# Cross-attention with a shifted band: the band's reads issued by GpSimd instead of SyncE

### What does this kernel compute?

```python
hq = (q @ Wq).reshape(Bq, Lq, D_K, N_HEADS)
attn = jnp.einsum('bidn,bjdn->bijn', hq, hk)
idx = Lq - 1 - jnp.arange(Lq)[:, None] + jnp.arange(Lk)[None, :]
b_full = jnp.einsum('bidn,jdn->bijn', hq, head_r)
attn = attn + jnp.take_along_axis(b_full, idx[None, :, :, None], axis=2)
...
attn = jax.nn.softmax(attn / jnp.sqrt(D_MODEL), axis=2)
out = jnp.einsum('bijn,bjdn->bidn', attn, hv)
```

### What was edited?

The function `rd_step` moves from SyncE's program to GpSimd's, with its waits and its two transfers unchanged, and the step `rd` moves from SyncE's list of steps to GpSimd's. Its place in the common order of steps stays as it is.

```diff
@@ SyncE
-                def rd_step(t):
-                    for k in range(NH // BQ):
-                        u = unit_of(t, k)
-                        sp.wait_ge(band_out[u % BR], 16 * (u // BR + 1))
-                    if t >= SLOTS:
-                        sp.wait_ge(pt_done, 3 * (t - SLOTS + 1))
-                    else:
-                        sp.wait_ge(u_ready, 1)
-                    for h in range(2):
-                        src = skew[t][ROWS * h:ROWS * h + ROWS]
-                        rows = bass.AP(src.tensor, src.offset + ROWS - 1, [[NH * WIN - 1, ROWS], [WIN, NH], [1, J]])
-                        sp.dma_start(s_heads(t)[ROWS * h:ROWS * h + ROWS], rows).then_inc(pos_in[t % SLOTS], 16)
-
-                do = {"ub": ub_step, "vi": vi_step, "bd": bd_step, "rd": rd_step}
+                do = {"ub": ub_step, "vi": vi_step, "bd": bd_step}
@@ GpSimd
+                def rd_step(t):
+                    for k in range(NH // BQ):
+                        u = unit_of(t, k)
+                        pool.wait_ge(band_out[u % BR], 16 * (u // BR + 1))
+                    if t >= SLOTS:
+                        pool.wait_ge(pt_done, 3 * (t - SLOTS + 1))
+                    else:
+                        pool.wait_ge(u_ready, 1)
+                    for h in range(2):
+                        src = skew[t][ROWS * h:ROWS * h + ROWS]
+                        rows = bass.AP(src.tensor, src.offset + ROWS - 1, [[NH * WIN - 1, ROWS], [WIN, NH], [1, J]])
+                        pool.dma_start(s_heads(t)[ROWS * h:ROWS * h + ROWS], rows).then_inc(pos_in[t % SLOTS], 16)
...
-                do = {"pre": pre, "mx": mx_step, "nm": nm_step, "xb": xb_step, "sp": sp_step, "rn": rn_step}
+                do = {"pre": pre, "rd": rd_step, "mx": mx_step, "nm": nm_step, "xb": xb_step, "sp": sp_step, "rn": rn_step}
```

### Where does the old version spend its time?

One profiled execution on the slowest core, in us unless ns is written; L12 is line 12 of the kernel. 1 busy time (PEld: TensorE's weight loads), 2 busy tenths in 40 slices (PEclk: granted clock), 3 DMA queues, 4 the chain that ended last, 5 costly groups with the idle time before them and its releaser, 6 DMA issues.

```text
span 448.1 us, 8416 instructions
## 1 busy us (share of the span) xinstructions
PE 382.8 (85%) x3024; PEld 277.9 (62%) x3034; DVE 290.7 (65%) x863; ACT 228.0 (51%) x435; POOL 118.7 (26%) x92
## 2 busy tenths in 40 slices
PE   8988899549899999968867986779978699999996
PEld 6776453214457566556643863659955488789896
DVE  1588224315749786896888798968688766454454
ACT  1435564406547655565564756874246765553421
POOL 0130000002726677244331484420242110021000
PEclk9989999859999999988988689899989989999999
DMA  8707361949999599376504000000000000000000
GB/s 269 271 12 208 122 240 72 203 170 184 232 294 232 141 190 239 136 201 98 93 1 170 20 0 0 3 0 1 1 1 23 0 3 1 1 23 2 1 23 25
DMA packets 58262, 43.78 MB, mean 98 GB/s; under 512 B 36710, under 2 KB 47470, under 8 KB 57965
## 3 DMA queue, kind: packets, MB, share of 16 engines
q1 hardware_dynamic: 51352, 39.01, 33.6%
q10 hardware_dynamic: 6869, 4.23, 3.2%
HBM read 21.28 MB, written 21.92 MB: 96 GB/s over the span
## 4 chain that ended last, share of the span: by engine, by line
PE 66%; DVE 14%; ACT 7%; issue 5%; POOL 2%; ACTq 2%; SPq 2%; DMA 2%; DVEq 0%
PE ps L1178 13%; PE ps L1017 9%; PE ps L991 6%; PE ps L1055 6%; PE ps L975 3%; PE ps L970 3%; PE ps L1161 3%; PE ps L1039 3%; PE ps L1163 2%; PE ps L1162 2%; PE ps L1019 2%; PE ps L923 2%; ACT RP L615 2%; SPq L345 2%; DVE RM L807 1%
## 5 line engine op out<-in xcount | busy, mean ns | idle before, releaser
L427 POOL TENSOR_TENSOR RS<-RS,mx 128x1232 f32<-128x1232 f32 x16 | 36.1, 2256 | 122.6 <-DVE mx L731 122.6
L615 ACT ACTIVATE RP<-ps,RL 128x512 f32<-128x512 f32 x64 | 43.5, 687 | 45.3 <-PE ps L1163 45.0
L1178 PEld LDWEIGHTS ps<-RE,RP 128*128 128x128 f32 x512 | 62.3, 197 | 4.6 <-issue 2.0
L1178 PE MATMUL ps<-RE,RP 128*128 128x128 f32 x512 | 64.1, 281 | 0.8 <-ACT RP L615 0.8
L889 DVE SCALAR_TENSOR_TENSOR x<-ps,RL,x 128x128 f32<-128x128 f32 x128 | 36.0, 345 | 43.3 <-PE ps L1178 41.7
L1017 PE MATMUL ps<-keysA,qT 128*128 128x512 f32 (+1 forms) x96 | 48.5, 589 | 9.1 <-DMA mov<-RT 8.7
L725 DVE TENSOR_TENSOR RS<-ps,RS 128x512 f32<-128x512 f32 (+1 forms) x48 | 26.8, 583 | 33.3 <-PE ps L1019 33.0
L991 PE MATMUL ps<-RP 64*64 64x140 f32 x1024 | 41.5, 290 | 7.0 <-ACT RP L506 2.9
L991 PEld LDWEIGHTS ps<-RP 64*64 64x64 f32 x1024 | 29.6, 133 | 26.7 <-issue 23.4
L431 POOL TENSOR_TENSOR RS<-RS,fac 128x1232 f32<-128x1232 f32 x16 | 36.0, 2249 | 24.9 <-DVE fac L741 24.1
L1055 PEld LDWEIGHTS ps<-outV,RT 128*128 128x128 f32 (+1 forms) x320 | 40.3, 204 | 2.5 <-issue 1.9
(11 more groups left out here) (152 smaller groups left out, 713.1 us busy)
## 6 DMA issues: line engine op xcount, KB each, us to landing
skew_scratch<-RP SPq DMA_DIRECT2D x64, 280.0 KB, 3.4
RS<-skew_scratch SPq DMA_DIRECT2D x32, 308.0 KB, 5.6
vo_scratch<-RW ACTq DMA_DIRECT2D x1, 2464.0 KB
outV<-vo_scratch SPq DMA_DIRECT2D x4, 576.0 KB, 5.7
x<-in_x SPq DMA_DIRECT2D x4, 256.0 KB, 9.1
RE<-in_ew SPq DMA_DIRECT2D x1, 1024.0 KB, 4.9
RP<-in_ew SPq DMA_DIRECT2D x1, 1024.0 KB, 7.0
out<-x SPq DMA_DIRECT2D x4, 256.0 KB, 2.3
```

The lines of the kernel that those rows point to most:

```text
L427: nc.gpsimd.tensor_tensor(s_heads(t), s_heads(t), wide(mx, t), ALU.subtract).then_inc(sm_sub, 1)
L615: nc.scalar.activation(ehT[:, k, :], ps[:, e1_bank(g, k), :], ACT.Silu, bias=eb1[:, k:k + 1]).then_inc(eh_done, 1)
L1178: last = nc.tensor.matmul(ps[:, e2_bank(g, e), D * k:D * k + D], ehT[:, 2 * e + i, P * k:P * k + P], ew2[:, 2 * e + i, :], start=(i == 0), ...
```

### What were the times without the change?

| | before |
|---|---|
| median of 3 runs | 447.77 us (445.76 to 450.26) |
| profiled execution, and its span | 449.9 us, 448.1 us |
| mean granted TensorE clock | 0.943 |
| TensorE busy | 382.8 us (85%) |
| VectorE busy | 290.7 us (65%) |
| ScalarE busy | 228.0 us (51%) |
| GpSimd busy | 118.7 us (26%) |
| TensorE's share of the chain that ended last | 66% |
| band writes: issues, KB each, us to landing | 64, 280.0, 3.4 |
| band reads: issues, KB each, us to landing | 32, 308.0, 5.6 |

### Faster or slower?

Slower: a run takes 4.8% more time than it did.

The changed kernel takes 470.29 us in the median of 4 runs (468.53 to 471.91), against 448.96 us for the kernel before in runs beside it. The ratio is 1.0485, with a 95% interval of 1.0413 to 1.0558: slower by 21.3 us. Medians and ratios here are of fast runs: one run of 640.94 us at a granted clock of 0.552, of the kernel with only tiles 14 and 15 read by GpSimd, is left out, and so are two of 458.79 and 460.40 us of the kernel in which three tiles are read at other places.

The account below looks back on a forecast made before the run. The prediction took TensorE to bound the stretch from first to tenth maximum subtraction, with 29.35 us spare on GpSimd. Eighteen issues at 3.7 us take 67 us, growing it by 38 us: 447.8 + 38 is about 486 us, range 449 to 545.

Parts of the forecast that it names:

- later there is room, so I add nothing there: After the tenth maximum subtraction: GpSimd has room, so nothing is added to the 447.8 + 38 us.
- the price of an issue: GpSimd's cost per read issue: 3.7 us, if each of 1,024 pieces costs two columns at 1.83 ns; 18 take 67 us.
- the prediction's own test: First to tenth maximum subtraction: 18 issues fit only if one costs GpSimd at most 29.35 / 18 = 1.63 us.
- the mechanism that the prediction named: In GpSimd's order, reads stand between softmax subtractions and multiplications that exponentials and transposes need; the stretch grows by 38 us.
- TensorE bounds the stretch: First to tenth maximum subtraction: TensorE is busy for 65.75 of 68.76 us, GpSimd for 39.41 us.
- Freeing SyncE is worth little: Taking 32 issues of 0.666 us off SyncE ends little waiting; its reads were held up only 8.6 us.
- The prediction's way to a faster kernel: Issues cost no more than on SyncE, reads land before additions: 446 us; chances 0.07 faster by over 1%, 0.16 within 1%.

### Why the prediction got the direction right and the size for a wrong reason

The prediction was 486 us (449 to 545), slower; the kernel took 470.29 us, slower by 4.85%. The direction and the range held. Two steps of the sum did not, and that the time still fell into the range was luck: the prediction charged GpSimd's issue time to the first ten tiles, where at the measured price there was room for it, and nothing to the later tiles, where more than half of the loss lay.

Below, "from tile 6 to tile 9" means from the start of GpSimd's maximum subtraction of tile 6 to that of tile 9.

**The main cause.** The change put each read at a new place in an engine's order, and 11.6 of the 20.4 us between the profiled spans come from two tiles. GpSimd could issue the reads of tiles 14 and 15 only behind the subtraction of tile 13 and two norm steps, at 237.8 and 249.8 us, where SyncE had issued its last reads by 213 us. VectorE then waited 12.4 us for them, TensorE's next score products for VectorE, and the time from the subtraction of tile 13 to that of tile 14 grew from 17.9 to 29.5 us. With those two reads moved forward in GpSimd's own order the kernel took 460.0 us instead of 470.3. With only those two on GpSimd it took 459.1 us against 448.8 us. With every read on SyncE, but those two held to the same place by waits, it took 459.5 us against 448.0 us. So for this part it is the place and not the engine.

**Step that failed: "later there is room, so I add nothing there".** GpSimd had room late in the attention, as the prediction said: from the tenth subtraction to 249.5 us it was busy for 30.08 of 77.45 us before the change. But room is not what an in-order engine needs. A read that wants nothing but to be issued waits for everything written ahead of it: that of tile 14 was issued at 237.77 us, right after a 2.25 us subtraction, and at 216.12 us when it stood earlier in the same engine's order. The prediction had the order of the steps in front of it and counted issues instead of asking when each would start. The Trainium skill, "PSUM — Partial Sum Buffer", section "Engine vs sequencer instructions", calls the queues of ScalarE, VectorE and GpSimd "strict FIFO"; these two times agree.

**Step that failed: the price of an issue.** The prediction put it at 3.7 us, two columns' time for each of 1,024 pieces. From that, and from the 29.35 us that GpSimd had to spare between the first maximum subtraction and the tenth, it took a growth of 38 us in that stretch. Measured, an issue costs GpSimd 0.82 us. Eighteen of them are 14.8 us, inside the 29.35 us, so by the prediction's own test this stretch should have lost nothing. The Trainium skill, "DMA: Bandwidth & Descriptors" (the page that the prediction calls "DMA engines"), section "Anatomy of one DMA — SWDGE (gpsimd) path", says that many descriptors can be emitted before their cost shows up; the 0.82 us for 1,024 pieces is in line with that, though every read here has the same size, so no run shows where such a cost would begin.

**The stretch lost 8.2 us all the same**, in two halves, and neither is the sum of the issues. From tile 6 to tile 9 it lost 4.1 us: the issues for tiles 8 to 11, 6.56 us with a 1.1 us wait, stood ahead of subtractions and multiplications, and the subtraction of tile 7 started 2.5 us after its maximum was ready, where before the change GpSimd had stood waiting for it. With these four tiles given back to SyncE (and tiles 6, 14 and 15 read at better places) that part took 19.61 us, exactly the time of the kernel before, and the whole kernel 451.97 us. So the mechanism that the prediction named, reads in front of softmax steps, is real, but it bites where GpSimd has no gap and not on the average of a stretch in which it has 29 us. Giving the four reads back takes away their issue time and their place at once, so here the runs do not tell one from the other. A second link is seen in the traces and was not isolated: two of VectorE's factor steps ran beside GpSimd's delayed steps and took 2.78 and 1.97 us, against 0.34 and 0.35 us before the change. With two of the four reads given back it was not enough: the next reads crowded the same engine, and the kernel took 455.96 us.

From tile 3 to tile 6 it lost 4.1 us, on the other side of the change. GpSimd issued the read of tile 6 nine microseconds earlier than SyncE had, among the loads of the value matrix, and TensorE waited 3.2 us for those. Its first product with them then held matmuls of up to 550 ns where 275 is usual, and the mean granted clock of 135 to 145 us was 0.83, which is part of it at 1.2 GHz; before it was 1.00. With that read later the wait was gone, and 2.6 of the 4.1 us came back in two of three traces; in the third, where 0.8 us came back, the clock of those 10 us was 0.89. The Trainium skill, "DMA: Bandwidth & Descriptors", section "Queues, rings and completion order", says that each DMA engine takes turns between the queues that have work, packet by packet. The loads' longer landing, 9.8 us instead of 6.0 in the median, agrees; whether the turns or the bytes alone delayed them was not separated. With the read moved away they still took 7.4 to 7.8 us, so it was not the only cause of the delay.

**What held.** TensorE bounds the stretch: with the reads of tiles 8 to 11 off GpSimd it is busy for 39.32 of the 40 us from 145 to 185 us, as before the change. Freeing SyncE is worth little: no part between two subtractions became shorter by the change. (Of the waits of SyncE's reads the prediction gave 8.6 us; with 9.8 us before the first read and 4.8 us for band writes they were 23.2 us, and the gain was small all the same.) The first subtraction started 2.7 us earlier in the changed kernel than in the kernel before, but kernels with SyncE's reads at that point started it 1.5 and 2.3 us earlier as well, so most of this is spread between runs. The prediction's way to a faster kernel needed reads that land ahead of their additions; three did not, for 15.5 us.

**What stays open.** With the reads of tiles 6, 14 and 15 at better places and those of tiles 8 to 11 on SyncE the kernel was still 4 us behind, 1.0123 (1.0052 to 1.0195). Its trace shows no such loss: 1.5 us more from tile 3 to 6 and 1.2 us more from tile 9 to 13 than in the kernel before, 1.6 us less from tile 13 to 14, a first subtraction 3.1 us earlier, and a profiled execution of 447.5 us, the shortest of its four. Where the other runs lose was not settled. The last 2.4 us of the changed kernel, behind tile 15, go with a granted clock of 0.95 there, against 0.97 before, and were not isolated.

### What carries over to other kernels?

When a transfer changes its issuing engine, work out for each one when the instruction ahead of it on the new engine finishes, and compare that with when its data is needed; total spare time on that engine does not show it: a stretch with 29.35 us to spare still lost 8.2 us here. Then look at both ends: a read that comes later than before may be waited for, one that comes earlier may run into other loads. To tell the engine from the place, put the old engine at the new place with a wait; here that cost the same 11 us.

### What did the runs show of the hardware?

- A read of 64 rows x 16 heads x 308 bytes costs GpSimd 0.82 us to issue (0.817 to 1.040), against 0.67 us on SyncE, and the profile counts it as busy time of GpSimd.
- The 10.09 MB of the reads went in 3,072 packets, 3.3 KB each, on GpSimd's queue. From SyncE's queue, whose line before the change stands here, the same 10.09 MB (39.01 less 28.92) and 33,280 packets (51,352 less 18,072) are gone.

```profile
q1 hardware_dynamic: 51352, 39.01, 33.6%
```

- A tenth of the packets made the transfers little cheaper: the packets of SyncE's queue took 33.6% of 448.1 us, or 150.6 us, before, and those of both queues 18.5% and 11.7% of 468.5 us, or 141.5 us, after. A read landed 6.6 us after its issue instead of 5.6.
- Two of VectorE's factor steps (128x16) took 2.78 and 1.97 us, each ending with a GpSimd step of 1,232 columns beside it; the same two took 0.34 and 0.35 us before the change, where only the last 0.3 us of such a step lay beside them.
